# A preLN attention and mixture-of-experts kernel: the transposes of chunks 2 and 3 by DMA instead of TensorE, and a list schedule with other lengths

### What does this kernel compute?

```python
def reference(x, Wq, Wk, Wv, Wp, gate_w, w_gate_up, w_down, shared_gate_up, shared_down):   # x: (1, 2048, 256) f32
    x = x + attn(layernorm(x))      # 16 query heads, 4 key/value heads, head size 16
    x = x + moe(layernorm(x))       # 16 experts, top 2, inner size 176; a shared expert of inner size 352

# attn
    Q, K, V = heads(x @ Wq.T), heads(x @ Wk.T), heads(x @ Wv.T)
    Q, K = apply_rope(Q), apply_rope(K)
    scores = einsum('bkgtd,bksd->bkgts', Qg, K) / sqrt(16)
    attn = softmax(where(causal, scores, finfo.min))
    out = einsum('bkgts,bksd->bkgtd', attn, V)          # then @ Wp.T

# moe
    scores = softmax(x @ gate_w.T); the top 2 of 16 give the weights
    y = sum over experts of weight * (silu(g) * u) @ w_down  + (silu(gs) * us) @ shared_down
```

### Which lines change?

- For chunks 2 and 3 ("parked") the 20 stacks are gone. ScalarE issues four stores of a tile each (`park`), from `big` to a DRAM tensor, and after they have landed one transposing transfer (`fetch`) of 512 rows x 2560 columns back into the same place in `big`; ScalarE waits for the stores in its own order. TensorE waits for the fetch before the first max that reads such a chunk.
- The two unused 16-column pieces of each head are now set to 1.0 for the key heads (before, one of the two) and for the query heads of chunks 2 and 3 by GpSimd, since the transfer moves all 128 columns.
- The lengths that the list schedule assumes, its weights, and the depth by which maxima run ahead (`DEEP`, 5 to 4 units) are others; it also counts a switch cost on TensorE.

```diff
--- before.py
+++ after.py
@@ -31,7 +31,7 @@
 SCALE = D ** -0.5
 PSLOT = 3
 SHIFTS = 2
-DEEP = 5
+DEEP = 4
 RBANKS = 4
 SBANKS = 3
 SPARE = 8
@@ -95,24 +95,29 @@
     return [(k, (HQ + g) // 2) for hh, r, k in pieces] + [(c, (GH * g + pieces[0][0]) // 2)]
 
 
+
+PARKED = (2, 3)
 STACK_QUEUE = []
 for n in range(len(MAXES)):
     for cf in stacks_of(n):
-        if cf not in [x[1] for x in STACK_QUEUE]:
+        if cf[0] not in PARKED and cf not in [x[1] for x in STACK_QUEUE]:
             STACK_QUEUE.append((n, cf))
 
 
 
 COLUMN = 1 / 2400
-LENGTH = {"rotate": 0.75, "take_v": 0.4, "cast_h": 1.28, "cast_m": 1.28, "sub1": 1.45, "sub2": 1.6, "stats": 2.2, "root": 1.5,
-          "norm": 1.1, "apply": 0.6, "rank": 2.0, "take": 0.62}
-COPIES = {"cast_h": 2.8, "cast_m": 1.5}
-TURNED = {"turn": (0.3, 0.68), "turn_out": (0.3, 0.69), "project": (1.75, 0.69), "turn_x": (0.3, 0.69), "logits": (0.3, 0.25),
-          "shift": (0.25, 0.4)}
+LENGTH = {"rotate": 0.73, "take_v": 0.35, "cast_h": 1.22, "cast_m": 1.22, "sub1": 1.41, "sub2": 1.6, "stats": 2.0, "root": 1.5,
+          "norm": 1.1, "apply": 0.55, "rank": 2.0, "take": 0.54,
+          "park": 1.5, "fetch": 0.4}
+LANDS = {"park": 14.0, "fetch": 14.0}
+COPIES = {"cast_h": 3.5, "cast_m": 1.45}
+TURNED = {"turn": (0.44, 0.6), "turn_out": (0.44, 0.61), "project": (1.75, 0.62), "turn_x": (0.44, 0.61), "logits": (1.78, 0.2),
+          "shift": (0.25, 0.35)}
 BEGINS = {"rotate": "DVE", "sub1": "DVE", "sub2": "DVE", "stats": "DVE", "norm": "DVE", "rank": "DVE", "take_v": "ACT",
-          "cast_h": "ACT", "cast_m": "ACT", "root": "ACT", "apply": "ACT", "take": "ACT"}
+          "cast_h": "ACT", "cast_m": "ACT", "root": "ACT", "apply": "ACT", "take": "ACT",
+          "park": "ACT", "fetch": "ACT"}
 ON_RING = ("stack", "max", "shift", "turn", "turn_out", "project", "turn_x", "logits")
-PASSED = 0.2
+PASSED, SWITCH = 0.2, 0.09
 
 
 def width(m):
@@ -138,7 +143,11 @@
     if kind == "stack":
         return [("sub2", e[1]), ("copies", e[1])]
     if kind == "max":
-        return [("stack", *cf) for cf in stacks_of(e[1])]
+        return [("fetch", cf[0]) if cf[0] in PARKED else ("stack", *cf) for cf in stacks_of(e[1])]
+    if kind == "park":
+        return [("sub2", e[1]), ("copies", e[1])]
+    if kind == "fetch":
+        return [("park", e[1])]
     if kind == "shift":
         return [("split", e[1])]
     if kind == "score":
@@ -170,10 +179,10 @@
 
 
 
-    STACK_LEAD, URGENT = 30, 0.2
-    NEAR, AGE = 0.1, 0.1
-    SCORES, VALUES, STACKS, REST, SHIFT, TURN = 0.5, 3.0, 0.9, 3.0, -3.0, -2.0
-    order, banks, on_dve = [], {}, []
+    STACK_LEAD, URGENT = 16, 0.4
+    NEAR, AGE = 0.05, 0.1
+    SCORES, VALUES, STACKS, REST, SHIFT, TURN = -0.05, 3.14, 0.39, 2.98, -3.0, 0.73
+    order, banks, on_dve, on_pe = [], {}, [], [False]
     free = {"PE": 27.0, "DVE": 29.0, "ACT": 29.0, "POOL": 27.0, "SP": 0.0}
     bank = [0.0] * RBANKS
     end = {("rotate", 1, 3): 28.4, ("rotate", 1, 4): 30.8, ("take_v", 1): 28.4, ("sub2", 0): 29.4, ("copies", 0): 29.5,
@@ -198,6 +207,10 @@
     def put(e, at):
         order.append(e)
         kind = e[0]
+        if kind not in BEGINS:
+            quarters = kind in ("max", "score", "values")
+            free["PE"] += SWITCH * (quarters != on_pe[-1])
+            on_pe.append(quarters)
         b = ring(e) if kind in ON_RING else ()
         banks.update({e: b} if b else {})
         if kind == "qkv":
@@ -205,36 +218,38 @@
         elif kind == "turn_xn":
             end[e] = run("ACT", run("PE", at, 0.9), 1.1)
         elif kind == "stack":
-            t = run("PE", at, 0.45) + PASSED
-            if max(t, free["DVE"]) + 0.62 <= max(t, free["ACT"]) + 1.0:
+            t = run("PE", at, 0.54) + PASSED
+            if max(t, free["DVE"]) + 0.61 <= max(t, free["ACT"]) + 0.96:
                 on_dve.append(e)
-                end[e] = run("DVE", t, 0.62)
+                end[e] = run("DVE", t, 0.61) + 0.1
             else:
-                end[e] = run("ACT", t, 1.0)
+                end[e] = run("ACT", t, 0.96) + 0.1
         elif kind == "max":
             u, pieces = MAXES[e[1]]
             diag = e[1] in ON_DIAG
             w = P * (pieces[0][1] + 1) if diag else CW
             t = run("PE", at, len(pieces) * (w * COLUMN + 0.005)) + PASSED
-            end[e] = run("DVE", t, 0.08 + 0.00104 * w if diag else 0.16 + 0.54 * len(pieces)) + 0.05
+            end[e] = run("DVE", t, 0.075 + 0.00105 * w if diag else 1.14) + 0.1
             if e[1] + 1 == MAXES_TO[u]:
                 order.append(("split", u))
                 end["split", u] = run("POOL", run("DVE", 0.0, 0.15) + PASSED, 1.5)
         elif kind == "score":
-            end[e] = run("ACT", run("PE", at, width(e[1]) * COLUMN + 0.005) + PASSED, 0.17 + width(e[1]) / 1200) + 0.05
+            end[e] = run("ACT", run("PE", at, width(e[1]) * COLUMN + 0.005) + PASSED, 0.11 + 0.00084 * width(e[1])) + 0.1
             if e[2] == GH - 1:
                 end["probs", e[1]] = run("POOL", end[e], 0.63) + 0.1 if e[1] in DIAG else end[e]
         elif kind == "values":
-            end[e] = run("PE", at, 0.14 + width(e[1]) * 4 * COLUMN) + 0.1
+            end[e] = run("PE", at, 0.02 + width(e[1]) * 4 * COLUMN) + 0.2
         elif kind in TURNED:
             turn, copy = TURNED[kind]
-            end[e] = run("DVE", run("PE", at, turn) + PASSED, copy)
+            end[e] = run("DVE", run("PE", at, turn) + PASSED, copy) + 0.1
         else:
             end[e] = run(BEGINS[kind], at, LENGTH[kind]) + 0.1
         for i in b:
             bank[i] = end[e]
         if kind == "shift":
             end[e] = run("SP", end[e], 1.8) + 2.2
+        elif kind in LANDS:
+            end[e] += LANDS[kind]
         elif kind in COPIES:
             end["copies", e[1]] = run("POOL", end[e], COPIES[kind])
         if ("open",) not in end and ("take_v", NCH - 1) in end:
@@ -246,6 +261,7 @@
         "front": [("qkv", 2, i) for i in range(CT)] + [("turn_xn", 3)] + [("qkv", 3, i) for i in range(CT)],
         "rotate": [x for c in (2, 3) for x in (*(("rotate", c, n) for n in range(4)), ("take_v", c), ("rotate", c, 4))],
         "cast": [(kind, c) for c in range(1, NCH) for kind in ("cast_h", "sub1", "cast_m", "sub2")],
+        "park": [(kind, c) for c in PARKED for kind in ("park", "fetch")],
         "stack": [("stack", *cf) for n, cf in STACK_QUEUE],
         "max": [("max", n) for n in range(len(MAXES))],
         "shift": [("shift", u) for u in range(len(UNITS))],
@@ -496,6 +512,10 @@
 
         xd = nc.dram_tensor("xd", (T, C), F32, kind="Internal").ap()
         ys = nc.dram_tensor("ys", (TOPK * T + SLOTS * P, C), F32, kind="Internal").ap()
+
+        parts_d = nc.dram_tensor("parts_d", (len(PARKED), CW, HQ + HK, P), BF16, kind="Internal").ap()
+        parked = [sem(f"parked{c}") for c in PARKED]
+        fetched = [sem(f"fetched{c}") for c in PARKED]
 
         x_in = [sem(f"x_in{c}") for c in range(NCH)]
         w_in = sem("w_in")
@@ -661,9 +681,10 @@
             pool.memset(csum[:, :, :], 0.0).then_inc(consts, 1)
 
 
-            pool.memset(heads[:, HQ:, :].rearrange("p h (i s d) -> p h i s d", i=NT, s=SPARE)[:, :, :, NP_, :], 1.0
-                        ).then_inc(consts, 1)
-            pool.wait_ge(consts, 19)
+            tiles_of = heads[:, :, :].rearrange("p h (i s d) -> p h i s d", i=NT, s=SPARE)
+            pool.memset(tiles_of[:, HQ:, :, NP_:, :], 1.0).then_inc(consts, 1)
+            pool.memset(tiles_of[:, 0:HQ, CT * PARKED[0]:, NP_:, :], 1.0).then_inc(consts, 1)
+            pool.wait_ge(consts, 20)
 
             def copy_h(c):
                 pool.wait_ge(cast_h, c + 1)
@@ -804,7 +825,22 @@
                     act.activation(hT[0:IH, b, 0:2 * P], ps[0:IH, TB, 0:2 * P], ACT.Copy).then_inc(ht_taken, 1)
 
             for e in ORDER:
-                if e[0] == "stack" and e not in ON_DVE:
+                if e[0] == "park":
+
+                    c = e[1]
+                    act.wait_ge(sub2, 2 * (c + 1))
+                    act.wait_ge(copied_parts, 6 * (c + 1))
+                    act.wait_ge(consts, 20)
+                    for i in range(CT):
+                        t = CW * c + P * i
+                        act.dma_start(parts_d[PARKED.index(c), P * i:P * i + P, :, :], heads[:, :, t:t + P]
+                                      ).then_inc(parked[PARKED.index(c)], 16)
+                elif e[0] == "fetch":
+                    c = e[1]
+                    act.wait_ge(parked[PARKED.index(c)], 16 * CT)
+                    act.dma_start(heads[:, :, CW * c:CW * c + CW], parts_d[PARKED.index(c)].rearrange("t h x -> t (h x)"),
+                                  transpose=True).then_inc(fetched[PARKED.index(c)], 16)
+                elif e[0] == "stack" and e not in ON_DVE:
 
                     _, c, f = e
                     rows, h0 = (KROW, 2 * f) if 2 * f < HQ else (SROW, 2 * f)
@@ -1334,7 +1370,10 @@
                 for c, f in stacks_of(n):
```

(5 more changed lines are left out.)

### What did one profiled run look like?

How to read it: one execution, slowest core, us unless ns; L and a number is a source line. 1 busy time by engine, 2 the same in 40 slices (tenths; PEclk the granted TensorE clock), 3 DMA queues, 4 the chain that set the end, 5 groups by cost and what they waited for, 6 DMA issues and landing times. The chain is left out here.

```text
span 775.4 us, 20816 instructions
## 1 busy us (share of the span) xinstructions
PE 689.3 (89%) x8061; PEld 375.1 (48%) x8062; DVE 538.3 (69%) x1305; ACT 422.7 (55%) x891; POOL 179.1 (23%) x285
## 2 busy tenths in 40 slices
PE   6865999989999999899999999989999988888893
PEld 4531444444444444435344334344666665566672
DVE  6699898888889989987889889141457333333328
ACT  5431677767777777586876867876323222222220
POOL 2433011110101011001001021222002566666520
PEclk9885899999999999999999999999999999999997
DMA  6000000000000000000000000002840222222228
GB/s 209 1 0 1 3 3 4 3 2 3 30 3 2 3 3 3 2 2 3 3 29 2 3 3 5 2 2 104 296 104 22 75 84 86 81 88 81 81 77 288
DMA packets 15032, 34.81 MB, mean 45 GB/s; under 512 B 2475, under 2 KB 9291, under 8 KB 14731
## 3 DMA queue, kind: packets, MB, share of 16 engines
q1 hardware_dynamic: 8323, 19.19, 7.4%
q0 software_dynamic: 4512, 12.33, 5.0%
q10 hardware_dynamic: 2112, 2.10, 0.8%
HBM read 23.05 MB, written 10.35 MB: 43 GB/s over the span
## 5 line engine op out<-in xcount | busy, mean ns | idle before, releaser
L864 ACT ACTIVATE probs<-ps 128x512 f32<-128x512 f32 (+3 forms) x640 | 300.1, 537 | 96.4 <-PE ps L1439 92.6
L1131 DVE TENSOR_REDUCE part<-ps 128x2 f32<-128x1024 f32 x192 | 229.9, 1221 | 33.4 <-PE ps L1418 32.1
L1418 PE MATMUL ps<-big 96*32 96x512 bf16 (+3 forms) x2560 | 192.1, 359 | 20.3 <-DVE part L1131 11.8
L1439 PE MATMUL ps<-big 99*32 99x512 bf16 (+3 forms) x2560 | 195.0, 350 | 9.3 <-ACT probs L864 6.8
L1455 PE MATMUL ps<-probs,V 128*32 128x512 f32 (+3 forms) x1280 | 146.5, 532 | 0.6 <-POOL probs L710 0.6
L1418 PEld LDWEIGHTS ps<-big 96*32 96x32 bf16 x2560 | 64.6, 96 | 132.8 <-DVE part L1131 58.0
L1439 PEld LDWEIGHTS ps<-big 99*32 99x32 bf16 x2560 | 69.3, 95 | 99.6 <-ACT probs L864 54.9
L1137 DVE CUSTOM_DVE_ANT_0 unread<-ps,maskq 128x128 f32<-128x128 f32 (+3 forms) x256 | 114.0, 484 | 4.0 <-PE ps L1418 2.6
L710 POOL TENSOR_SCALAR_AFFINE_SELECT probs<-probs 128x512 f32<-128x512 f32 x64 | 40.6, 635 | 269.8 <-ACT probs L864 269.8
L1533 PE MATMUL ps<-big,probs 128*128 x188 | 64.6, 466 | 10.9 <-issue 10.8
L723 POOL DMA_INDIRECT probs<-xd,tok_i x47 | 45.6, 970 | 84.3 <-DVE tok_i L1042 55.7
(11 more groups left out here) (160 smaller groups left out, 658.1 us busy)
## 6 DMA issues: line engine op xcount, KB each, us to landing
big<-wgu SPq DMA_DIRECT2D x1, 5632.0 KB
xn<-ys SPq DMA_DIRECT2D x16, 256.0 KB, 5.0
big<-wdn SPq DMA_DIRECT2D x1, 2816.0 KB
x_sb<-x SPq DMA_DIRECT2D x4, 512.0 KB, 7.1
xd<-xn ACTq DMA_DIRECT2D x4, 512.0 KB, 4.1
out<-x_sb SPq DMA_DIRECT2D x8, 256.0 KB, 3.7
big<-shift_rows SPq DMA_DIRECT2D x64, 3.0 KB
probs<-xd,tok_i POOLq DMA_INDIRECT x47
```

The lines of the kernel that those rows point to most:

```text
L864: act.activation(probs[:, m % PSLOT, h, lo:CW], ps[:, SCB + (GH * m + h) % SBANKS, lo:CW], ACT.Exp, scale=SCALE).then_inc(exp_done, 1)
L1131: dve.tensor_reduce(rows, ps[:, BANK[e]:BANK[e] + 2, :], AX.X, ALU.max).then_inc(used, 1)
L1418: s = pe.matmul(ps[q:q + VC, BANK[e] + i, 0:w], Qs[0:KROW, GH * g + hh, t + q:t + q + VC], Ks[0:KROW, g, CW * k:CW * k + w], start=True, s ...
L1439: s = pe.matmul(ps[q:q + VC, SCB + n % SBANKS, lo:CW], Ks[0:SROW, g, P * j + q:P * j + q + VC], Qs[0:SROW, GH * g + h, CW * c + lo:CW * (c ...
```

### How fast was the old version?

| | |
|---|---|
| three runs | 779.82, 788.01, 790.67 us |
| profiled execution, its own time | 777.15 us |
| its span | 775.4 us |
| TensorE (PE) busy | 689.3 us, 89% |
| TensorE weight loads (PEld) busy | 375.1 us, 48% |
| VectorE (DVE) busy | 538.3 us, 69% |
| ScalarE (ACT) busy | 422.7 us, 55% |
| GpSimd (POOL) busy | 179.1 us, 23% |

### Did it help?

New time over old: 1.018, so slower.

The changed kernel took 793.61 us (median of 10 runs, 792.19 to 794.75); the kernel before took 788.15 us beside it (median of 10, 774.96 to 790.67). The ratio that counts is 1.018, 95% interval 1.0141 to 1.022: it goes by the undisturbed runs of before alone, which lie near 780 us, while most of the ten were in a slower state of the chip, so the two medians, 0.7% apart, understate the loss. The changed kernel is slower, by 1.4 to 2.2%; whether the loss is over 2% is not settled. The profiled execution took 790.7 us with a span of 789.0 us, 13.6 us more than the 775.4 us of before.

What follows compares the result with a forecast made beforehand. TensorE was taken to bound attention from about 100 to 500 us; 10 us from stacks plus 2 us from turns and order, less 0 to 2 us of fill, took 788 us to 777, shaded to 776 us, range 758 to 793 us.

Steps and rivals of the forecast that it cites:

- TensorE sets the pace: Attention stage, about 100 to 500 us: TensorE busy 95 to 97% at full clock, VectorE close behind at 87 to 89%.
- about 10 of 13 us: Attention stage: removing 20 of 40 stacks frees 13 us of TensorE, of which 10 us count as gained.
- the changed turns: On TensorE: fewer turns between transposes and quarter matmuls, and the re-balanced order, give 2 us more.
- the new lengths and weights of the schedule: List schedule: its new lengths can move some us either way.
- 20 to 70 us for the stores of a chunk: Stores of chunks 2 and 3: 10240 pieces of 256 bytes each chunk, over 16 DMA engines; the schedule assumes 14 us.
- 0.11 us for a packet of 2.3 KB: Hardware queue: time per packet, from 0.074 x 16 x 775 / 8323; small packets should be cheaper.
- the transfers themselves are hidden: Stores of chunks 2 and 3: their data is needed only when those chunks' units begin, much later.
- The strongest way to the other side: 60 to 110 us: ScalarE waits at the fetch for stores, two 20 to 30 us stalls, about 800 us; over 2% slower 0.10.
- the forecast gain of 11 us: Whole kernel: 10 us from stacks plus 2 us from turns and order, less 0 to 2 us for GpSimd's extra fill.

### Why was the prediction wrong?

The main cause of the outcome: issuing the transfers holds the engine that issues them. Four stores of a chunk (2.6 MB in pieces of 256 bytes) took ScalarE 9.2 us and a transposing transfer 9.7 us, 37.8 us in all between 56 and 118 us, exactly where ScalarE has to copy stacks, take V and begin the exp. The first exp moved from 85.8 to 99.7 us, and 9 us after it ScalarE was held once more, for 9.7 us. With the same transfers issued by SyncE the kernel took 774.0 us, 0.993 of the kernel before, where the changed kernel took 793.6 us, 1.018 of it.

The books, in medians:

| kernel | us | step |
|---|---|---|
| new schedule, all 40 stacks, no transfers | 779.8 | |
| 20 stacks gone, nothing in their place | 767.7 | -12.1 |
| transfers in their place, issued by SyncE | 774.0 | +6.3 |
| transfers issued by ScalarE (the change) | 793.6 | +19.6 |

(The first three were timed together, on one chip; the last was timed apart from them. By the ratios to the kernel before, each beside its own runs of it, 1.018 against 0.993, the last step is 2.5%, also about 20 us. The 767.7 us are a median of four runs, from 761.3 to 768.0 us.)

Point by point:

- The prediction said that TensorE sets the pace from 100 to 500 us and that the 20 stacks, 0.65 us of TensorE each, give back about 10 of 13 us, and 2 us with the changed turns. Right in size: leaving them out took 12.1 us off, known to some 5 us; how it divides between the transposes and the turns, no run shows.
- It said that the new lengths and weights of the schedule could move some us either way. They moved nothing that can be measured: 779.8 us with them and all the stacks, 0.9988 of the kernel before, with an interval that spans 1.
- It estimated 20 to 70 us for the stores of a chunk, from 0.11 us for a packet of 2.3 KB. Too long: each of the eight stores landed 4.8 to 7.9 us after its issue, and the four of chunk 2, issued from 56.2 us on, had all landed by about 70 us. The row that it took, q1 with 8323 packets, is SyncE's queue alone: with the issue moved to SyncE, q1 carried 49475 packets, and q10, ScalarE's, its 2112 of before. The packets of ScalarE's queue rose from 2112 to 43264 and its share of 16 engines from 0.8% of 775 us to 6.8% of 789 us: (0.068 x 789 - 0.008 x 775) x 16 / 41152 = 0.018 us for each, stores and transposing transfers together.
- The step that failed: "the transfers themselves are hidden". The sum charged the issuing engine nothing, and gave no reason for that. The data was indeed early enough (no matmul waited for a fetch), but the term "ScalarE's time to issue", 37.8 us of hold, was missing from it. The forecast looked for the effect from 100 to 500 us, where TensorE sets the pace; the hold fell between 56 and 118 us. The price of a hold is not its length: moved to SyncE, about the same hold (38.6 us) cost 6 us, traffic included, and the one long wait that it left to TensorE, 10.6 us, is for a small transfer that SyncE issued late. On ScalarE it cost 26 us over no transfers at all (793.6 against 767.7), with three waits of TensorE of 8.2, 7.0 and 8.0 us and a clock that stayed at 0.50 from 80 to 100 us, where it had been 0.93. Nor is the first exp the price: it came at 82.8 us with all the stacks (779.8 us) and at 87.9 us with nothing in the place of 20 of them (767.7 us).
- The strongest way to the other side, about 800 us under a chance of 0.10 for slower by over 2%, named the right engine, the right stretch and nearly the right size, but the wrong mechanism, so its nearness is luck: ScalarE was to stand at the fetch until the stores had landed. The first transposing transfer began at 71.17 us, 5.7 us after the issue of the last store had ended (65.4 us), about 1 us after that store had landed, and directly behind the cast, without a wait of its own. The hold is in the issue; it came with every transfer (9.2 us for four stores, 9.5 to 10.4 us for a transposing transfer, whichever of the two engines issued) and did not hang on a slow store.
- The time fell 0.6 us above the stated range of 758 to 793 us, but the miss is larger than that. The range was set round 788 us, the median of three runs of before, and ended at 1.006 of it; the measured ratio was 1.018. The kernel before took 781.2 us (25 runs) beside the experiments; from there the forecast gain of 11 us would have ended near 770 us, where the kernel with nothing in the place of the stacks stood (767.7 us).

The Trainium skill, "DMA: Bandwidth & Descriptors", section "Rules for kernel authors", says to issue a transfer early, compute, and wait on its semaphore late, so that the fixed setup cost overlaps. The trace agrees for the data, which no matmul waited for, and adds the issue: it was not overlapped on the issuing engine, but took 9.2 and 9.7 us of it. The same section of the Trainium skill says that spreading transfers over issuing engines only saves the time that a sequencer takes to issue them; the runs agree, and here that time was more than the whole loss: moving the issue took the ratio from 1.018 to 0.993.

The lengths that the list schedule assumed for ScalarE (1.5 us for the stores, 0.4 us for the fetch) were six and 24 times too short, but telling it 9.2 and 9.7 us only brought the ratio from 1.018 to 1.010: this schedule moved work about, but ScalarE, whose exp every score needs, was held for 38 us all the same.

What stays open: whether larger pieces than 256 bytes, or stores spread in time between the scores of the middle of attention, where ScalarE is idle for a quarter of the time, would make the hold shorter or free, and whether SyncE would cost less if it sent that small transfer, the shift rows of the first scores, ahead of the second chunk's stores. None was tried.

### What carries over to other kernels?

A transfer has three prices: when its data lands, what it takes from the DMA engines, and how long it holds the engine that issues it. For the transfers of thousands of small pieces here the third decided the outcome, while a load of 5.6 MB in larger pieces held its issuing engine for 0.36 us; so do not take it from the bytes, but read it in the row of the issuing engine's queue, and charge it to that engine's timeline at the place where it stands. Moving the issue to an idle engine is the cheap test, but look at what that engine must send next: here a small, urgent transfer stood behind a chunk's stores and was issued about 8 us late (an estimate).

### What did the runs show of the hardware?

- A transposing transfer of 512 rows x 2560 bf16 columns (2.6 MB) held its issuing engine 9.5 to 10.4 us, on ScalarE and on SyncE nearly alike, and landed 11.7 to 13.9 us after its issue.
- The four stores of chunk 2 (each 128 rows x 20 pieces of 256 bytes, 640 KB) took 0.67, 2.48, 2.95 and 3.04 us to issue, and landed 4.9, 7.2, 7.8 and 7.8 us after the start of their issue. The DMA engines moved 212 to 218 GB/s from 58 to 69 us at a share of 0.94 to 0.97. The first store of a chunk is issued fast and the others, the same in shape, about four times as slowly; 640 KB at 217 GB/s is 3.0 us, the length of the last two issues, so it looks as if they go at the pace at which the engines take the pieces. This is an inference, no run varied the size of a piece.
- The bytes alone do not set the hold: in the same execution ScalarE issued stores of 512 KB in 0.37 us each and SyncE a load of 5632 KB in 0.36 us. Their packets are larger: 2.3 KB on the mean of SyncE's queue (19.19 MB in 8323), 1 KB on ScalarE's before the change (2.10 MB in 2112).

```profile
L836 ACTq DMA_DIRECT2D parts_d<-big x8: 550/2689/3187, 56.2 to 87.0; - x8
L841 ACTq DMA_TRANSPOSE big<-parts_d x2: 9665/9716/9767, 71.2 to 108.4; - x2
...
L886 ACTq DMA_DIRECT2D xd<-xn x4: 366/366/411, 328.6 to 577.7; - x4
L624 SPq DMA_DIRECT2D big<-wgu x1: 355/355/355, 552.7 to 552.7; - x1
```

These rows are the issues of the changed kernel's stores and transposing transfers, and of two kinds of transfer in larger pieces (ns, minimum, median and maximum; first and last start).

- An idle TensorE costs twice. In 90 to 100 us its granted clock was 0.50 (1.2 GHz) in the changed kernel, after 7 us in which it stood still; in the kernel before it was 0.86 on the mean of 80 to 90 us, of which TensorE was busy 9.2 us, and 1.00 (2.4 GHz) in 90 to 100 us. The stop of 8.0 us behind the last hold shows the fall: a group of four matmuls of 512 columns took 0.40 us before it (at 108.6 us) and 0.62 us after it (at 118.8 us). The Trainium skill, "TensorE: Matmul & The Clock Gate", Part 1, says that the gate follows how busy TensorE has been recently; these rows agree.
